# Two context half-blocks of a pair of heads joined into one, with three half buffers of turned probabilities

## The chip, the cores and the metric

The kernel runs on one core of a Trainium2 chip. The metric is device time in microseconds (us). The kernel before took 1151.44 us, the median of three runs (1148.74, 1151.47 and 1151.44). Engines are named as in the profile: PE is TensorE's matrix product, PEld its loading of weights, DVE is VectorE, ACT is ScalarE, POOL is GpSimd and SP is SyncE.

## The reference

One block of a network on 8 sequences of 512 tokens with 128 features: a layer norm, then self-attention with 16 heads of 64 and a bias by relative position, and beside it a mixture of experts (31 routed experts, the best 3 for each token, and a shared one). Both are added to the input. The change touches the attention alone:

```python
q = (hidden_states @ Wq).reshape(B, S, H, dh)          # the same for k and v
scores = jnp.einsum('bqhd,bkhd->bhqk', q, k) * scale + position_bias
probs = jax.nn.softmax(scores, axis=-1)
ctx = jnp.einsum('bhqk,bkhd->bqhd', probs, v).reshape(B, S, H * dh)
attn_output = ctx @ Wo
...
x = x + _L0_attn_ref(xn, ...) + _L0_ffn_ref(xn, ...)
```

## The kernel before

Each engine has its own program, written out by hand; the engines meet only at semaphores. A sequence is a *batch* i (0 to 7), and two heads are a *pair* hp (0 to 7), numbered p = 8 i + hp through the whole run. A pair takes eight *steps* k = 0 to 7: two heads times four tiles of 128 queries. Batches 0 and 1 run *early*, with the routing beside them; then the routed experts are computed; then batches 2 to 7 run. The order in each program is fixed: an engine that waits holds up everything behind it in its own program.

What one step m (with k = m mod 8) is on each engine:

- PE (`attend` of the tensor program): two products of 512 columns give the scores of 128 queries against 512 keys (L1179 with the high part of the queries, L1180 with the low part), into one of two score banks. Then it turns the probabilities of the step three earlier, four transposes of 128x128 (`turn_probs`, L1089). Between these two, in steps 1 and 5, stands `attend_half` (L1109): the context of one half of the *previous* pair, sixteen products of 256 columns with 64 weight columns each, two heads alternating. Further: in step 0 the output projection of the pair before (`mix`, L1120), in step 2 the reciprocal sums of the softmax are turned (`turn_shares`, four transposes, L1096), in step 3 the next keys are projected, in step 4 values (in most pairs), in step 6 queries (each three products, L1012 to L1014).
- DVE: a shift of the scores (L668 clears a column, L669 adds the bias and finds the minimum), and after it: in step 0 the reciprocal of the sums and their spreading (L502, L507); in step 1 `low_queries`, the low part of the next pair's queries, two operations (L485), read out of a projection bank; in steps 2 and 3 `double_queries`, two copies each (L492, L493), which put the high part of the next pair's queries into both halves of the partitions for one head; in step 5 values and `low_keys` (two operations, L497); in step 7 the context times the sums (`context`, L513).
- ACT: the exponential of the shifted scores (L848), then `gather_turned` (L823), which copies the probabilities turned in this step from PE's bank to the SBUF, where `attend_half` reads them.

The turned probabilities lie in two half buffers of the arena, `pT[:, 0]` and `pT[:, 1]`, one for products 0 to 3 and one for products 4 to 7 of a pair. The copy of a half's first product waits until the half before last has been attended (L822).

`turn_shares` writes the projection bank that `low_queries` reads. So PE waits there not only for the sums (`spread_ready`) but for `low_queries` of the next pair (`q_low_ready`, L1093 and L1094), which DVE issues in step 1, one step ahead of PE's step 2:

```python
if k in (1, 5) and follows:
    attend_half(i if hp > 0 else i - 1, (hp - 1) % HP, k // 4)
...
if k == 2 and follows:
    turn_shares(p - 1, p + (2 if pair_after else 1))
```

Of the kernel before, what the change touches and what calls it, by code (L numbers as in the profile page):

```python
# [17 lines left out]
P = 128  # L18
B, S, D = 8, 512, 128
H, DH = 16, 64  # L20
HP = H // 2
QT = S // P
# [19 lines left out]
EARLY = 2  # L42
FREE = 8
PAIR = 2 * QT
# [5 lines left out]
def attention_moe(nc, x, Wq, Wk, Wv, Wo, table, ws1, bs1, ws2, bs2, expert_rows, Be2, Wr, br, onehot, out):  # L50
    ctx = ExitStack()
    with ctx:
        def sb(name, shape, dt=F32):
            return ctx.enter_context(nc.sbuf_tensor(name, shape, dt))
# [36 lines left out]
        def part_of_arena(first, count):  # L91
            return arena[:, first * S:(first + count) * S]
# [10 lines left out]
        spread = part_of_arena(RING, 1).rearrange("p (t a d) -> p t a d", t=QT, a=2)  # L103
        v = [part_of_arena(first, QT).rearrange("p (t d) -> p t d", t=QT) for first in (8, 24)]
        pT = part_of_arena(16, 2 * QT).rearrange("p (g a t q) -> p g a t q", g=2, a=2, t=QT)
        ctxT = sb("ctxT", [P, 2, S])
        attT = sb("attT", [D, S])
        gatesT = sb("gatesT", [E, S])
# [17 lines left out]
        score_bank, turn_bank, proj_bank, ctx_bank, att_bank = bank[0:2], bank[2:4], bank[4:6], bank[6], bank[7]  # L126
# [89 lines left out]
        attended, ctx_ready, mixed, att_ready, att_turned, o_ready = map(sem, ("attended", "ctx_ready", "mixed", "att_ready", "att_turned", "o_ready"))  # L216
# [8 lines left out]
        def cnt(n):  # L225

            return n + FREE
# [18 lines left out]
        def half_of(a):  # L246

            return slice(a * DH, (a + 1) * DH)

        def where(m):  # L250

            return m // 2 % 2, m % PAIR // HALF * 2 + m % 2

        def tiles(ap):
            return ap.rearrange("p (t q) -> p t q", q=P)
# [210 lines left out]
        def _(dve):  # L466
# [22 lines left out]
            def double_queries(p, parity, a):  # L489
                dve.wait_ge(q_high_ready, cnt(p + 1))  # L490
                dve.wait_ge(scored, cnt(PAIR * (p - 1)))
                w.tensor_copy(q_high[half_of(0), parity, a, :], q_own[half_of(a), :])  # L492
                w.tensor_copy(q_high[half_of(1), parity, a, :], q_own[half_of(a), :]).then_inc(q_ready, 1)  # L493

            def low_keys(p, parity, a):
                dve.wait_ge(k_high_ready, cnt(2 * p + a + 1))
                w.tensor_tensor(keys[half_of(1 - a), parity, a, :], proj_bank[1][half_of(a), :], keys[half_of(a), parity, a, :].bitcast(F32),  # L497
                                ALU.subtract).then_inc(k_ready, 1)
# [158 lines left out]
            def attend(i, early, first, last):  # L657
                next_values = not last and not (early and not first)
                for m in range(SCORES):
                    hp, k, n, (a, qt) = m // PAIR, m % PAIR, SCORES * i + m, where(m)  # L660
                    p, u, parity = HP * i + hp, 2 * hp + a, hp % 2
                    follows, pair_after = hp > 0 or not first, hp < HP - 1 or not last
# [33 lines left out]
                        double_queries(1, 1, m // 7)  # L696
                    if k == 1 and pair_after and follows:
                        low_queries(p + 1, 1 - parity)
                    if k in (2, 3) and pair_after and follows:
                        double_queries(p + 1, 1 - parity, k - 2)  # L700
                    if begins:
                        route(hp, k)
                    if k == 5 and pair_after:
                        for b in range(2):
                            low_keys(p + 1, 1 - parity, b)
                    if k == 7 and follows:
                        context(p - 1, 1 - parity)
                    if not first and m == PAIR + 1:
# [61 lines left out]
            for c in range(B):  # L770
# [3 lines left out]
                if 2 <= c < 5:  # L774
                    k, wx = c - 2, (wq, wk, wv)[c - 2]
# [24 lines left out]
        def _(act):  # L800
# [17 lines left out]
            def gather_turned(i, m):  # L818
                half, n, (a, qt) = m // HALF, SCORES * i + m, where(m)
                act.wait_ge(turned, cnt(n + 1))  # L820
                if m % HALF == 0:
                    act.wait_ge(attended, cnt(2 * HP * i + half - 1))  # L822
                a_.copy(pT[:, half % 2, a, :, m % 2 * P:(m % 2 + 1) * P],  # L823
                        turn_bank[m % 2][:, :].rearrange("p (k q) -> p k q", k=QT)).then_inc(pT_ready, 1)

            def copy_shares(p):
# [172 lines left out]
        def _(pe):  # L999
# [99 lines left out]
            def attend_half(i, hp, part):  # L1099
                p = HP * i + hp  # L1100
                pe.wait_ge(pT_ready, cnt(PAIR * p + HALF * (part + 1)))
                if part == 0:
                    pe.wait_ge(ctx_ready, cnt(p))
                    pe.wait_ge(v_ready, cnt(V_COUNT * i + (4 if hp < HP // 2 else V_COUNT)))
                rows = slice(part * S // 2, (part + 1) * S // 2)
                for kt in range(QT):
                    for a in range(2):
                        h = 2 * hp + a
                        last = T.matmul(ctx_bank[half_of(a), rows], v[h * 2 // H][:, kt, h % (H // 2) * DH:(h % (H // 2) + 1) * DH], pT[:, part, a, kt, :],  # L1109
                                        start=kt == 0, stop=kt == QT - 1)  # L1110
                last.then_inc(attended, 1)

# [53 lines left out]
            def attend(i, first, last, early=False):  # L1166
                next_values = not last and not (early and not first)
                for m in range(SCORES):
# [15 lines left out]
                    if restarts and m in (1, 2):  # L1184
                        pe.wait_ge(ye_ready, cnt(GROUPS - LAG + m))
                        project_values(i, m - 1, p + 2, p, p + 1)
                    if k in (1, 5) and follows:
                        attend_half(i if hp > 0 else i - 1, (hp - 1) % HP, k // 4)
                    if m >= TURN_LAG:
                        turn_probs(i, m - TURN_LAG)  # L1190
                    elif not first:
                        turn_probs(i - 1, SCORES + m - TURN_LAG)
# [158 lines left out]
```

## Time and profile before

| | us |
|---|---|
| median of three runs | 1151.44 |
| profiled execution, its own time | 1149.53 |
| profiled execution, span of the core | 1147.9 |
| PE busy in it | 1093.5 (95%) |
| DVE busy | 866.6 (75%) |
| ACT busy | 876.3 (76%) |
| POOL busy | 306.9 (27%) |

The profile is of one execution, and its span leaves out 1.6 us at the ends. PE's busy time counts overlapping products once each time they are in flight, so 95% doesn't say that PE can't be faster. TensorE's clock stood at its full level in all forty slices of the page. A time in the rows is counted from the start of the span.

### The profile page before, as it was taken

The numbers are of one execution on the slowest core, as the hardware profiler recorded it, in microseconds if no ns is written. First come the engines' busy times: TensorE is split into PE (matmuls) and PEld (weight loads), VectorE is DVE, ScalarE is ACT, GpSimd is POOL, SyncE is SP. The second block draws the span as 40 slices with busy tenths as digits, with TensorE's granted clock in tenths as the row PEclk, the third lists the DMA queues.
The fourth block names the chain that finished last, engine by engine and source line by source line (L and its number), as shares of the span: only waits on it lengthen the run. The fifth ranks groups of instructions, "written<-read, shape, count | busy, mean of one in ns | idle before, by whom it ended". The sixth has DMA issues, their size and how long they took to land.

```text
span 1147.9 us, 22538 instructions
## 1 busy us (share of the span) xinstructions
PE 1093.5 (95%) x6997; PEld 785.8 (68%) x6997; DVE 866.6 (75%) x2705; ACT 876.3 (76%) x2033; POOL 306.9 (27%) x342
## 2 busy tenths in 40 slices
PE   5879999999899999989999999999999999999997
PEld 2566666777679977656776767666776777677764
DVE  6688997777755588877877777778777777778773
ACT  4866877788856688777887878877887778887884
POOL 2200047777011166770610042002400070002000
PEclk9999999999999999999999999999999999999999
DMA  7690002214167721110200010000100020000000
GB/s 224 225 413 23 1 29 68 89 65 157 42 179 218 212 72 54 47 51 8 67 10 1 1 54 25 1 1 24 54 1 1 21 57 1 1 1 22 1 1 10
DMA packets 67698, 72.71 MB, mean 63 GB/s; under 512 B 6465, under 2 KB 55392, under 8 KB 67456
## 3 DMA queue, kind: packets, MB, share of 16 engines
q1 hardware_dynamic: 38000, 37.68, 10.0%
q0 software_dynamic: 8224, 19.41, 5.7%
q10 hardware_dynamic: 21360, 14.21, 4.0%
q8 instruction: 59, 0.97, 0.3%
q14 instruction: 55, 0.45, 0.1%
HBM read 41.34 MB, written 29.93 MB: 62 GB/s over the span
## 4 chain that ended last, share of the span: by engine, by line
PE 85%; DVE 6%; issue 4%; DMA 2%; ACT 2%; SPq 0%; DVEq 0%; ACTq 0%
PE bank L1109 20%; PE bank L1089 19%; PE bank L1180 9%; PE bank L1179 9%; PE bank L1120 6%; PE bank L1012 4%; PE bank L1014 4%; PE bank L1013 3%; PE bank L1258 3%; PE bank L1266 2%; PE bank L1096 2%; DVE ctxT L513 2%; PE bank L1249 1%; DMA shared_outputs<-arena 1%; PE bank L1119 1%
## 5 line engine op out<-in xcount | busy, mean ns | idle before, releaser
L848 ACT ACTIVATE arena<-arena,zmin 128x512 f32<-128x512 f32 x512 | 371.4, 725 | 140.5 <-DVE zmin L669 135.3
L669 DVE CUSTOM_DVE_ANT_0 arena<-bank,strip 128x512 f32<-128x512 f32 x512 | 350.7, 688 | 105.8 <-issue 95.1
L823 ACT COPY arena<-bank 128x512 f32<-128x512 f32 x512 | 294.4, 576 | 64.9 <-PE bank L1089 58.2
L1089 PE MATMUL bank<-mirror,arena 128*128 128x128 f32 x2048 | 315.1, 277 | 13.0 <-ACT arena L823 12.9
L1089 PEld LDWEIGHTS bank<-mirror,arena 128*128 128x128 f32 x2048 | 241.2, 140 | 121.7 <-ACT arena L848 40.3
L1179 PE MATMUL bank<-keys,q_high 128*128 128x512 f32 x512 | 247.4, 483 | 4.7 <-DVE zmin L669 3.1
L1109 PE MATMUL bank<-arena 128*64 128x256 f32 x2048 | 248.8, 385 | 1.3 <-DVE arena L536 1.3
L1109 PEld LDWEIGHTS bank<-arena 128*64 128x64 f32 x2048 | 136.0, 136 | 103.8 <-issue 42.0
L1180 PE MATMUL bank<-keys,q_low 128*128 128x512 f32 x512 | 202.7, 396 | 0.0
L441 POOL TENSOR_TENSOR xin_rest<-xr,xin_rest 128x512 f32<-128x512 f32 x8 | 10.2, 1281 | 414.2 <-DVE o L529 414.2
L1179 PEld LDWEIGHTS bank<-keys,q_high 128*128 128x128 f32 x512 | 96.9, 189 | 29.9 <-issue 20.8
L1180 PEld LDWEIGHTS bank<-keys,q_low 128*128 128x128 f32 x512 | 97.5, 190 | 22.4 <-issue 14.1
L437 POOL DMA_INDIRECT picked<-expert_outputs,slot_b x96 | 93.2, 971 | 34.0 <-issue 29.2
L848 ACT ACTIVATION_READ_ACCUMULATOR arena<-arena,zmin 128x1 f32 x512 | 97.8, 191 | 0.0
L497 DVE TENSOR_TENSOR keys<-bank,keys 64x512 fp32r<-64x512 f32 x128 | 88.1, 688 | 12.2 <-ACT keys L816 8.5
L485 DVE SCALAR_TENSOR_TENSOR q_low<-bank,q_own 64x512 fp32r<-64x512 f32 x128 | 87.8, 686 | 3.7 <-ACT q_own L811 2.8
L668 DVE MEMSET zmin<- 128x1 f32 x512 | 30.2, 59 | 68.5 <-PE bank L1180 63.4
L816 ACT CAST keys<-bank 64x512 fp32r<-64x512 f32 x128 | 74.5, 582 | 1.6
L1120 PE MATMUL bank<-ctxT,wo 128*128 128x512 f32 x128 | 69.7, 627 | 3.3 <-DVE ctxT L513 1.8
L403 POOL DMA_INDIRECT expert_slots<-xr,slot_of x48 | 47.8, 997 | 82.8 <-DVE slot_of L598 68.4
L493 DVE CAST q_high<-q_own 64x512 fp32r<-64x512 f32 x128 | 59.7, 467 | 1.7
L492 DVE CAST q_high<-q_own 64x512 fp32r<-64x512 f32 x128 | 56.0, 438 | 2.1
(175 smaller groups left out, 1335.6 us busy)
## 6 DMA issues: line engine op xcount, KB each, us to landing
expert_slots<-picked SPq DMA_DIRECT2D x16, 512.0 KB, 13.1
picked<-expert_slots SPq DMA_DIRECT2D x32, 256.0 KB, 3.2
expert_outputs<-arena ACTq DMA_DIRECT2D x32, 256.0 KB, 3.5
strip<-bias_by_position SPq DMA_DIRECT2D x16, 448.0 KB, 7.7
xr<-normalised POOLq DMA_DIRECT2D x12, 256.0 KB, 3.3
arena<-in_expert_rows_dram ACTq DMA_DIRECT2D x1, 2698.5 KB
arena<-_attn_hidden_states_dram SPq DMA_DIRECT2D x8, 256.0 KB, 6.8
normalised<-arena SPq DMA_DIRECT2D x2, 1024.0 KB, 6.5
```

The source lines that it names most:

```text
L437: g.indirect_dma_start(out=picked[:, t, k, :], out_offset=None, in_=expert_dram[:, :], in_offset=bass.IndirectOffsetOnAxis(ap=slot_b[:, t, ...
L485: last = w.scalar_tensor_tensor(reversed_rows(q_low[own, parity, a, :]), tiles(proj_bank[0][own, :]), -SCALE, reversed_rows(q_own[own, :]. ...
L497: w.tensor_tensor(keys[half_of(1 - a), parity, a, :], proj_bank[1][half_of(a), :], keys[half_of(a), parity, a, :].bitcast(F32), ALU.subtra ...
L669: w.tensor_tensor_reduce(out=probs[:, m % RING, :], in0=score_bank[m % 2][:, :], in1=strip[:, u, (QT - 1 - qt) * P:(QT - 1 - qt) * P + S], ...
L816: a_.copy(keys[half_of(a), parity, a, :], proj_bank[1][half_of(a), :]).then_inc(k_high_ready, 1)
L823: a_.copy(pT[:, half % 2, a, :, m % 2 * P:(m % 2 + 1) * P], turn_bank[m % 2][:, :].rearrange("p (k q) -> p k q", k=QT)).then_inc(pT_ready, 1)
L848: a_.activation(tile, tile, ACT.Exp, bias=zmin[:, k:k + 1], scale=-1.0, accum_out=psums[:, parity, qt, a:a + 1]).then_inc(exped, 1)
L1089: last = T.transpose(turn_bank[m % 2][:, kt * P:(kt + 1) * P], probs[:, m % RING, kt * P:(kt + 1) * P], mirror[:, :])
L1109: last = T.matmul(ctx_bank[half_of(a), rows], v[h * 2 // H][:, kt, h % (H // 2) * DH:(h % (H // 2) + 1) * DH], pT[:, part, a, kt, :], star ...
L1120: T.matmul(att_bank[:, :], wo[:, hp, :], ctxT[:, hp % 2, :], start=hp == 0, stop=hp == HP - 1).then_inc(mixed, 1)
L1179: T.matmul(score_bank[m % 2][:, :], q_high[:, parity, a, rows], keys[:, parity, a, :], start=True, stop=False)
L1180: T.matmul(score_bank[m % 2][:, :], q_low[:, parity, a, rows], keys[:, parity, a, :], start=False, stop=True).then_inc(scored, 1)
```

## The change

In batches 2 to 7 both halves of a pair's context are issued in step 5, one behind the other, and nothing in step 1. Since the first half's probabilities are now read later, batches 2 to 7 get three half buffers (`pT_ring`, 12 rows of the arena in place of 8), used in turn, and the copy of a half's first product waits for the half three before it. On DVE the two doublings of the next pair's queries move: from step 2 to step 3, and from step 3 to step 5, where the second stands behind the two operations of `low_keys`. Batches 0 and 1 stay as they are.

```diff
         pT = part_of_arena(16, 2 * QT).rearrange("p (g a t q) -> p g a t q", g=2, a=2, t=QT)
+        pT_ring = part_of_arena(12, 3 * QT).rearrange("p (g a t q) -> p g a t q", g=3, a=2, t=QT)
...
+        def half_buffer(p, part):
+
+            if p < EARLY * HP:
+                return pT[:, part, :, :, :]
+            return pT_ring[:, (2 * (p - EARLY * HP) + part) % 3, :, :, :]
...
-                    if k in (2, 3) and pair_after and follows:
+                    if early and k in (2, 3) and pair_after and follows:
                         double_queries(p + 1, 1 - parity, k - 2)
+                    if not early and k == 3 and pair_after and follows:
+                        double_queries(p + 1, 1 - parity, 0)
                     if begins:
                         route(hp, k)
                     if k == 5 and pair_after:
                         for b in range(2):
                             low_keys(p + 1, 1 - parity, b)
+                    if not early and k == 5 and pair_after and follows:
+                        double_queries(p + 1, 1 - parity, 1)
...
                 if m % HALF == 0:
-                    act.wait_ge(attended, cnt(2 * HP * i + half - 1))
-                a_.copy(pT[:, half % 2, a, :, m % 2 * P:(m % 2 + 1) * P],
+                    act.wait_ge(attended, cnt(2 * HP * i + half - (1 if i < EARLY else 2)))
+                a_.copy(half_buffer(HP * i + m // PAIR, half % 2)[:, a, :, m % 2 * P:(m % 2 + 1) * P],
...
-                    if k in (1, 5) and follows:
+                    if early and k in (1, 5) and follows:
                         attend_half(i if hp > 0 else i - 1, (hp - 1) % HP, k // 4)
+                    if not early and k == 5 and follows:
+                        for part in range(2):
+                            attend_half(i if hp > 0 else i - 1, (hp - 1) % HP, part)
```

How the order of instructions moves, in pair 3 of batch 4 (p = 35). The numbers of lines are those of each kernel's own text: L1179, L1180, L1089, L1096 and L1109 of before are L1190, L1191, L1100, L1107 and L1120 of the changed kernel.

PE before, steps 1 and 2: scores (L1179, L1180), the first half of the context (L1109), turned probabilities (L1089), scores, turned probabilities, turned sums (L1096).

```order
L1179 MATMUL bank<-keys,q_high 128x512 [waits shifted]
L1180 MATMUL bank<-keys,q_low 128x512
L1109 MATMUL bank<-arena 64x256 [waits v_ready,ctx_ready,pT_ready]
L1109 MATMUL bank<-arena 64x256 x7
L1089 MATMUL bank<-mirror,arena 128x128 [waits pT_ready,exped]
L1089 MATMUL bank<-mirror,arena 128x128 x3
L1179 MATMUL bank<-keys,q_high 128x512 [waits shifted,k_ready,q_ready]
L1180 MATMUL bank<-keys,q_low 128x512
L1089 MATMUL bank<-mirror,arena 128x128 [waits pT_ready,exped]
L1089 MATMUL bank<-mirror,arena 128x128 x3
L1096 MATMUL bank<-mirror,arena 128x128 [waits q_low_ready,spread_ready]
```

PE in the changed kernel, the same two steps:

```order
L1190 MATMUL bank<-keys,q_high 128x512 [waits shifted]
L1191 MATMUL bank<-keys,q_low 128x512
L1100 MATMUL bank<-mirror,arena 128x128 [waits pT_ready,exped]
L1100 MATMUL bank<-mirror,arena 128x128 x3
L1190 MATMUL bank<-keys,q_high 128x512 [waits shifted,k_ready,q_ready]
L1191 MATMUL bank<-keys,q_low 128x512
L1100 MATMUL bank<-mirror,arena 128x128 [waits pT_ready,exped]
L1100 MATMUL bank<-mirror,arena 128x128 x3
L1107 MATMUL bank<-mirror,arena 128x128 [waits q_low_ready,spread_ready]
```

The context is gone from between the scores of step 1 and the turned sums of step 2; the wait of the turned sums for `q_low_ready` is the same.

DVE before, from the second operation of `low_queries` (step 1, L485) to the doubling of step 3: the shifts are L668 and L669, the doublings L492 and L493.

```order
L485 SCALAR_TENSOR_TENSOR q_low<-bank,q_own 64x4x128
L668 MEMSET zmin 128x1 [waits turned,scored]
L669 ISA arena,zmin<-bank,strip 128x512
L669 ISA zmin 128x1
L492 COPY q_high<-q_own 64x512 [waits scored,q_high_ready]
L493 COPY q_high<-q_own 64x512
L668 MEMSET zmin 128x1 [waits turned,scored]
L669 ISA arena,zmin<-bank,strip 128x512
L669 ISA zmin 128x1
L492 COPY q_high<-q_own 64x512 [waits scored,q_high_ready]
L493 COPY q_high<-q_own 64x512
```

DVE in the changed kernel, the end of step 3 (the first doubling, L499 and L500) and steps 4 and 5, where the second stands behind values (L543) and keys (L504):

```order
L499 COPY q_high<-q_own 64x512 [waits scored,q_high_ready]
L500 COPY q_high<-q_own 64x512
L675 MEMSET zmin 128x1 [waits turned,scored]
L676 ISA arena,zmin<-bank,strip 128x512
L676 ISA zmin 128x1
L675 MEMSET zmin 128x1 [waits turned,scored]
L676 ISA arena,zmin<-bank,strip 128x512
L676 ISA zmin 128x1
L543 COPY arena<-bank 128x512 [waits attended,v_projected]
L504 TENSOR_TENSOR keys<-bank,keys 64x512 [waits k_high_ready] x2
L499 COPY q_high<-q_own 64x512 [waits scored,q_high_ready]
L500 COPY q_high<-q_own 64x512
```

Both doublings have moved later; the order of `low_queries` behind the shift of step 1 has not.

## Rows read from the trace of the kernel before

**Rows 1.** The page: span, and busy time of each engine.
```profile
span 1147.9 us, 22538 instructions
PE 1093.5 (95%) x6997; PEld 785.8 (68%) x6997; DVE 866.6 (75%) x2705; ACT 876.3 (76%) x2033; POOL 306.9 (27%) x342
```
**Rows 2.** The page: the chain that ended last, by engine.
```profile
PE 85%; DVE 6%; issue 4%; DMA 2%; ACT 2%; SPq 0%; DVEq 0%; ACTq 0%
```
**Rows 3.** Windows: length, busy by engine, clock, DMA; batch 2, then batch 4.
```profile
401.00:524.00 123.00, 117.23 (x737) 83.38 (x737) 99.19 (x283) 97.85 (x225) 82.69 (x83) 1.00 0.20 54
...
646.45:768.98 122.53, 121.23 (x772) 85.83 (x771) 95.40 (x292) 97.83 (x227) 21.51 (x21) 1.00 0.07 19
```
**Rows 4.** Timeline, p = 35, steps 1 to 3: start, us, instruction, idle before.
```profile
695.38 0.40 PE L1180 MATMUL bank<-keys,q_low 128*128 128x512 f32 x1
...
695.71 1.95 PE L1109 MATMUL bank<-arena 128*64 128x256 f32 x16
...
695.83 0.69 DVE L669 CUSTOM_DVE_ANT_0 arena<-bank,strip 128x512 f32<-128x512 f32 x1 [0.50 <-issue]
...
696.44 1.39 DVE L485 SCALAR_TENSOR_TENSOR q_low<-bank,q_own 64x512 fp32r<-64x512 f32 x2
...
698.00 0.48 PE L1179 MATMUL bank<-keys,q_high 128*128 128x512 f32 x1
...
698.78 0.06 DVE L668 MEMSET zmin<- 128x1 f32 x1 [0.96 <-PE bank L1180]
...
698.99 0.60 PE L1096 MATMUL bank<-mirror,arena 128*128 128x128 f32 x4
...
699.34 0.47 PE L1179 MATMUL bank<-keys,q_high 128*128 128x512 f32 x1
```
**Rows 5.** Timeline, p = 35, steps 5 and 6.
```profile
702.85 0.40 PE L1180 MATMUL bank<-keys,q_low 128*128 128x512 f32 x1
...
703.18 1.95 PE L1109 MATMUL bank<-arena 128*64 128x256 f32 x16
...
704.62 1.41 DVE L497 TENSOR_TENSOR keys<-bank,keys 64x512 fp32r<-64x512 f32 x2
...
705.47 0.47 PE L1179 MATMUL bank<-keys,q_high 128*128 128x512 f32 x1
...
705.78 0.39 PE L1180 MATMUL bank<-keys,q_low 128*128 128x512 f32 x1
...
706.25 0.06 DVE L668 MEMSET zmin<- 128x1 f32 x1 [0.21 <-PE bank L1180]
...
706.37 0.47 PE L1012 MATMUL bank<-xnT,wq 128*128 128x512 f32 x1
```
**Rows 6.** The chain in order of time: blocks of context, start and us.
```profile
318.58 3.60 PE bank L1109 x32
...
910.45 1.88 PE bank L1109 x16
```
**Rows 7.** Timeline at the end of batch 1: the turned sums wait.
```profile
315.56 1.39 DVE L485 SCALAR_TENSOR_TENSOR q_low<-bank,q_own 64x512 fp32r<-64x512 f32 x2
...
317.09 0.63 PE L1096 MATMUL bank<-mirror,arena 128*128 128x128 f32 x4 [0.41 <-DVE q_low L485]
```
**Rows 8.** Doublings on DVE and GpSimd's work: timelines of batches 2 and 3.
```profile
463.82 4.13 POOL L448 TENSOR_TENSOR xin_rest<-xin_rest,picked 128x512 f32<-128x512 f32 x3 [0.16 <-POOL picked L443]
...
465.40 1.41 DVE L493 CAST q_high<-q_own 64x512 fp32r<-64x512 f32 x1
...
552.01 2.76 POOL L443 TENSOR_TENSOR picked<-picked,gate_b 128x1536 f32<-128x1536 f32 x1
```
**Rows 9.** One line's instructions, from 524 us on: ns min/median/max.
```profile
L493 DVE CAST q_high<-q_own x78: 421/423/466, 530.4 to 1113.4; 64x512 fp32r<-64x512 f32 x78
```
**Rows 10.** Windows around a fall of the clock in batch 0: length, busy, clock, DMA.
```profile
54.00:67.00 13.00, 7.43 (x38) 5.41 (x36) 8.95 (x27) 5.31 (x14) 0.00 (x0) 1.00 1.04 411
...
67.00:72.00 5.00, 4.43 (x17) 3.65 (x17) 3.76 (x21) 3.83 (x10) 0.35 (x1) 0.66 1.03 419
```

More of the change, by code:

```diff
@@ L1108, in attend_half @@
                         h = 2 * hp + a
-                        last = T.matmul(ctx_bank[half_of(a), rows], v[h * 2 // H][:, kt, h % (H // 2) * DH:(h % (H // 2) + 1) * DH], pT[:, part, a, kt, :],
+                        last = T.matmul(ctx_bank[half_of(a), rows], v[h * 2 // H][:, kt, h % (H // 2) * DH:(h % (H // 2) + 1) * DH], half_buffer(p, part)[:, a, kt, :],
                                         start=kt == 0, stop=kt == QT - 1)
```

## Prediction

> **What bounds the kernel now.** I read the page first, then the windows by batch, then the timeline of one pair, and the chain last. On the page the reader is to see one engine far ahead: PE has 1093.5 of 1147.9 us [rows 1], and 85% of the chain is PE [rows 2]. In a batch from the third on PE is busy 121 of 122.5 us, while DVE has 95 and ACT 98 [rows 3]. So PE sets the pace, and an edit is worth what it takes from PE's program, unless it makes PE wait. Batch 4 is the type; batches 3 to 6 repeat it, and within it I take p = 35 (14.97 us) as the type of a pair.
>
> In the timeline of steps 1 to 3 [rows 4] the reader is to see two things. First, what a half block of context costs PE: from the second score product of step 1 (695.38) to the scores of step 2 (698.00) are 2.62 us; in step 6, which has no block, the same way to what follows the transposes is 0.59 us (705.78 to 706.37) [rows 5]. So a half block costs 2.03 us, not its 1.88 [rows 6]: the rest is a pause on the way in and out. Second, what DVE does beside it: the shift of step 1 starts at 695.83, as soon as the scores are there (DVE sat idle 0.50 us for them), then come the two operations of `low_queries`, 696.44 to 697.83. The turned sums on PE, which wait for these, start at 698.99. They come 1.16 us after the release, so the wait costs nothing today; but the block of 2.03 us stands between, and it is the cover.
>
> **The change part by part.** No instruction is added or removed; all is order and place.
>
> *One block in place of two (a gain).* In the new step 5, PE runs 32 products. A block of 32 takes 3.60 us where one of 16 takes 1.88 [rows 6], so step 5's way from the second score product to the next scores grows from 2.62 (702.85 to 705.47 [rows 5]) by 1.72 to 4.34, and step 1's falls from 2.62 to 0.59. That is 4.93 in place of 5.24: 0.31 us a pair. Batches 2 to 7 have 48 pairs, the first has no pair before it: 47 times 0.31 = 14.6 us. From below: only 2 x 1.88 - 3.60 = 0.16 a pair, 7.5 us, if the pauses outside the block stay.
>
> *The cover of `low_queries` is gone (a loss).* PE now reaches the turned sums 2.03 us sooner, at 696.96 on the clock of [rows 4]. DVE can't be sooner: its shift of step 1 already starts when the scores come, and these are not moved by the change. `low_queries` still ends at 697.83. What the release itself takes is in the trace once, at the end of batch 1, where no block stands before the turned sums: `low_queries` ends at 316.95, and the sums start 0.14 later, with "0.41 <-DVE q_low" beside them [rows 7]. Here that gives 697.97, a wait of 1.01 us, and transposes that start on an idle engine take 0.63 in place of 0.60 [rows 7, 4]: 1.04 us. Behind this wait stand all of PE's program, so the scores of step 3, the key projection, the values, the block; and for their scores DVE and ACT wait. Nothing gives the time back, since PE has no gap in steps 3 to 6 that could shrink. `low_queries` is in every pair but the last, and pair 0 of batch 2 has no turned sums: 46 times 1.04 = 47.8 us. The 46 are alike: in batches 3 to 7 the distance is 1.12 to 1.16 us, in one pair 0.97; in pair 1 of batch 2 it is 0.61, so there 0.5 us more. From below: released at once, 0.87 x 46 = 40.0. From above: a release twice as long, 1.18 x 46 = 54.3. I take the row, since it is the same two instructions.
>
> *The doublings.* The first moves from step 2 to step 3, 0.85 us on DVE [rows 9]. In step 2 DVE sat idle 0.96 us before the shift [rows 4]; it will now shift at once and wait in step 3 instead. The queries are asked for in step 0 of the next pair, some 7 us on. The second goes behind `low_keys` in step 5. There DVE had 0.21 us left before the shift of step 6 [rows 5]; the block is 1.72 longer and the doubling 0.85, so 1.08 are left. I cost both at nothing; without that cover it would be 0.85 a pair, as the shift of step 6 would come late.
>
> One place has less cover. In pair 1 of batches 3 to 7 GpSimd sums the experts' rows (the product of 2.76 us at 552.01, and three additions behind it) just where the second doubling now stands. Beside such work a doubling's copy took 1.41 us [rows 8], against a median of 0.42 [rows 9]: 2.0 us for two, 0.9 over the cover. But PE asks for the shift of step 6 two steps later, where about that much is left, so I take 0.2 us five times, 1.0, and keep 0 and 10 as ends. The Trainium skill, "SBUF — State Buffer", section "Who interferes with whom", says that a copy of this kind and a GpSimd instruction exclude each other, and whichever comes second waits for the whole of the other. By that the copy could stand behind the whole product, 2.76 us, and the sum would have up to 2 us more in each of five pairs; the row's 1.41 beside additions agrees in kind, and the end of 10 us above holds both.
>
> *Three half buffers.* The copy of a half's first product waits for a half attended earlier: for products 0 to 3 one from the pair before, for products 4 to 7 (copied in step 7) the first half of the block of step 5, done some 3 us before. No wait, no cost. In batch 2 the waits are other ones: PE is busy 4.0 us less there than in batch 4 [rows 3], around doublings that GpSimd slows; as all of them move, these 4 us may vanish or double. I take no change, and +-4.
>
> **Sum.** -14.6 + 47.8 + 0.5 + 1.0 = +34.7 us on the profiled execution's 1149.53, so 1184.2. The median of the three runs stands 1.9 above the profiled one, which gives **1186 us**, 3.0% slower. A steady pair should go from 14.97 to 15.70 us.
>
> The ends: 1149.5 + 1.9 + 40.0 - 14.6 - 4 = 1173, and 1151.4 + 54.3 - 7.5 + 4 + 10 = 1212.
>
> **Rivals.**
> - *The wait is hidden: faster, 1137 us.* If `low_queries` came 0.87 us sooner after the scores of step 1, PE would find it done, and the gain of 14.6 would stand alone: 1151.4 - 14.6. That decides at 697.83 against 696.96. For it: PE is the bound everywhere, and the total of DVE leaves 27 us a batch. Against: the totals don't help, since DVE is idle just before that shift [rows 4] and does nothing but the shift and `low_queries` between; and the trace shows this very wait where the cover is missing [rows 7].
> - *The two cancel: within 0.3%.* It needs a wait of 0.25 to 0.4 us a pair, so a distance of 1.7 where the rows have 1.16.
> - *ACT comes late too: slower still, 1209 us.* After the wait, steps 3 and 4 run close together: ACT has to finish two exponentials, two copies and the copy of the turned sums before the values of step 4 can use that bank. If it came 0.5 us late there, half of the wait of step 2, that is 46 x 0.5 = 23 on top. For it: ACT has the second largest load [rows 3]. Against: it is idle a fifth of the time.
> - *The clock falls: 1264 us.* In batch 0, after a window in which PE was busy 7.43 of 13 us, the granted clock was 0.66 over the next 5 us, so 1.7 us lost [rows 10]. Once a pair that is 78 us more. Against: in batch 2 PE also waits, and the clock is 1.00 [rows 3]; here it waits 1 us in 15.7. The Trainium skill, "TensorE: Matmul & The Clock Gate", section "Part 4: PE-mode transpose", says that transposes don't count as work for the gate as products do; by that the transposes around the wait would not help to keep the clock, but the trace has the same transposes at 1.00.
>
> **How the numbers follow.** Forecast 0.82, hidden 0.05, cancel 0.03, ACT late 0.08, clock 0.02. The forecast's own range is 1173 to 1212, though it needs several upper ends at once to pass 1200, so I give **1173 to 1203**; it leaves out the hidden case, the clock and about two thirds of the late ACT. The kernel's measurements tell about 0.3% (3.5 us) from no change: faster 0.05, same 0.03, slower 0.92.
>
> **What would show it.** In the profile after: the turned sums start 0.1 to 0.2 us after the end of `low_queries` in nearly every pair of batches 2 to 7, with a wait of about 1 us named after that line in the list of waits (some 46 us in all); the block of 32 in some 3.6 us; a steady pair of 15.7 us; the chain with more DVE than 6%, through the shift of step 1 and `low_queries`; doublings in step 5 that no one waits for, but slow in pair 1. I am wrong if the turned sums don't wait, or if PE waits elsewhere for ACT or for the shift of step 6, or if the granted clock is under 1.00 in those batches.

## The result, and the profile after

The changed kernel takes 1182.05 us (median of 4 runs, 1181.87 to 1184.05), the kernel before in the same session 1150.62 (4 runs, 1148.74 to 1151.47): 1.0281 times as long, 95% interval 1.0265 to 1.0297. The forecast was 1186, the range 1173 to 1203. The profiled execution took 1181.87, with a span of 1180.3.

The page after, beside [rows 1, 2]: busy times and the chain by engine.

```profile
span 1180.3 us, 22538 instructions
PE 1091.9 (93%) x6997; PEld 793.6 (67%) x6997; DVE 868.8 (74%) x2705; ACT 870.6 (74%) x2033; POOL 306.1 (26%) x342
PE 75%; DVE 12%; issue 7%; ACT 4%; DMA 1%; DVEq 0%; SPq 0%; ACTq 0%
```

No engine works longer than before: PE has the same 6997 products and 1.6 us less of busy time, and yet the span is 32.4 us longer. The lost time is idle time of PE. In the chain DVE has gone from 6% to 12%.

The list of waits of PE after (waits in total, times, longest):

```profile
PE bank L1107 <- DVE q_low L492: 37.4, 47, 1.0
PE bank L1100 <- ACT arena L834: 12.9, 24, 1.0
...
PEld bank L1107 <- issue: 47.2, 47, 1.2
```

L1107 is the turned sums, L492 `low_queries`. 46 of the 47 waits are new, one in every pair of batches 2 to 7 that has them; the other is the old one at the end of batch 1 [rows 7]. PE's own entry, 37.4, counts each wait from the end of the transposes before it, in the timeline below 0.85. The load of the weights for the same transposes (PEld) stood 47.2 us, a little over 1.0 each, against 47.8 in the sum. The timeline shows one of them. Pair p = 35 after, steps 1 and 2, then steps 5 and 6, for comparison with [rows 4, 5]:

```profile
707.12 0.39 PE L1191 MATMUL bank<-keys,q_low 128*128 128x512 f32 x1
707.56 0.69 DVE L676 CUSTOM_DVE_ANT_0 arena<-bank,strip 128x512 f32<-128x512 f32 x1 [0.49 <-issue]
707.71 0.48 PE L1190 MATMUL bank<-keys,q_high 128*128 128x512 f32 x1
708.17 1.39 DVE L492 SCALAR_TENSOR_TENSOR q_low<-bank,q_own 64x512 fp32r<-64x512 f32 x2
709.70 0.63 PE L1107 MATMUL bank<-mirror,arena 128*128 128x128 f32 x4 [0.85 <-DVE q_low L492]
710.09 0.47 PE L1190 MATMUL bank<-keys,q_high 128*128 128x512 f32 x1
...
713.60 0.40 PE L1191 MATMUL bank<-keys,q_low 128*128 128x512 f32 x1
713.92 3.67 PE L1120 MATMUL bank<-arena 128*64 128x256 f32 x32
716.70 0.42 DVE L499 CAST q_high<-q_own 64x512 fp32r<-64x512 f32 x1
717.94 0.47 PE L1190 MATMUL bank<-keys,q_high 128*128 128x512 f32 x1
718.72 0.06 DVE L675 MEMSET zmin<- 128x1 f32 x1 [1.17 <-PE bank L1191]
```

PE now goes from the scores of step 1 to those of step 2 in 0.59 (707.12 to 707.71), as there is no block. DVE does what it did: shift, then `low_queries` until 709.56. The sums start 0.14 later. From the scores of step 2 to those of step 3 it takes 2.38 us (707.71 to 710.09) where [rows 4] has 1.34. Step 5 takes 4.34 from its second score product to the next scores, the block in it 3.67.

The starts of the first score product of every step, subtracted, show the whole of it. These are worked out from the timelines of all the kernels tried (each name stands again at its experiment below); us per step of pair 35, then the pair:

```
step                  0     1     2     3     4     5     6     7    pair
before              1.77  3.25  1.34  1.67  1.60  2.85  1.66  0.82  14.97
after               1.77  1.22  2.38  1.67  1.60  4.58  1.68  0.82  15.71
e1_doublings        2.24  3.25  1.34  1.67  1.60  2.85  1.67  0.82  15.45
e8_second           2.08  3.25  1.33  1.68  1.60  2.85  1.67  0.82  15.28
e9_dbl34_before     1.77  3.25  1.34  1.68  1.60  2.85  1.67  0.82  14.97
e2_block            1.77  1.22  2.38  1.69  1.61  4.57  1.68  0.82  15.73
e3_ring             1.77  3.25  1.34  1.68  1.60  2.85  1.67  0.82  14.97
e4_ctxbank          1.77  1.22  1.34  1.83  2.24  4.57  1.68  0.82  15.47
e5_ctx_low2         1.77  1.22  1.34  1.83  1.60  4.57  1.68  0.82  14.81
e6_low0             1.77  1.22  1.55  2.56  1.60  4.57  1.68  0.82  15.77
e7_dbl34            1.77  1.22  1.33  1.84  1.59  4.58  1.68  0.82  14.82
```

After against before: -2.03, +1.04, +1.73, and nothing in the other steps beyond 0.02. The windows of batches 2 and 4 after (length, busy by engine, clock, DMA), beside [rows 3]:

```profile
403.03:526.87 123.84, 116.00 (x738) 84.31 (x737) 94.98 (x283) 96.41 (x225) 82.56 (x83) 1.00 0.19 54
655.25:783.61 128.36, 120.47 (x772) 86.83 (x771) 96.57 (x292) 96.91 (x227) 21.42 (x21) 1.00 0.06 18
```

Batch 4 takes 5.83 us more and batch 2 only 0.91 (122.93 before, from its first scores to the next batch's). The granted clock is 1.00, the level of 2.4 GHz, in both.

### The profile page after: what moved, and what is told of

The parts are those of the page before. It is cut to its first block, busy times and chain, and to the rows that moved or that the text cites. A ratio compares the mean times of both kernels' runs of the same rounds, so it can differ in the third digit from the quotient of the medians.

```text
span 1180.3 us, 22538 instructions
## 1 busy us (share of the span) xinstructions
PE 1091.9 (93%) x6997; PEld 793.6 (67%) x6997; DVE 868.8 (74%) x2705; ACT 870.6 (74%) x2033; POOL 306.1 (26%) x342
## 4 chain that ended last, share of the span: by engine, by line
PE 75%; DVE 12%; issue 7%; ACT 4%; DMA 1%; DVEq 0%; SPq 0%; ACTq 0%
PE bank L1120 18%; PE bank L1100 15%; PE bank L1190 7%; PE bank L1191 7%; PE bank L1131 5%; DVE q_low L492 5%; PE bank L1023 3%; PE bank L1025 3%; PE bank L1024 3%; PE bank L1107 3%; PE bank L1272 3%; PE bank L1280 2%; DVE ctxT L520 2%; DVE arena L676 1%; PE bank L1263 1%
## 5 line engine op out<-in xcount | busy, mean ns | idle before, releaser
L1100 PE MATMUL bank<-mirror,arena 128*128 128x128 f32 x2048 | 312.6, 275 | 13.1 <-ACT arena L834 12.9
L1100 PEld LDWEIGHTS bank<-mirror,arena 128*128 128x128 f32 x2048 | 244.2, 140 | 113.3 <-issue 33.9
L1190 PE MATMUL bank<-keys,q_high 128*128 128x512 f32 x512 | 247.5, 483 | 2.7 <-DVE keys L504 1.6
L1120 PE MATMUL bank<-arena 128*64 128x256 f32 x2048 | 240.1, 385 | 1.8 <-DVE arena L543 1.8
L1120 PEld LDWEIGHTS bank<-arena 128*64 128x64 f32 x2048 | 140.8, 137 | 94.5 <-issue 28.4
L1191 PE MATMUL bank<-keys,q_low 128*128 128x512 f32 x512 | 202.6, 396 | 0.0
L1190 PEld LDWEIGHTS bank<-keys,q_high 128*128 128x128 f32 x512 | 97.0, 190 | 27.9 <-issue 18.9
L1191 PEld LDWEIGHTS bank<-keys,q_low 128*128 128x128 f32 x512 | 97.7, 191 | 22.8 <-issue 14.1
L504 DVE TENSOR_TENSOR keys<-bank,keys 64x512 fp32r<-64x512 f32 x128 | 88.1, 688 | 11.4 <-ACT keys L827 7.6
L492 DVE SCALAR_TENSOR_TENSOR q_low<-bank,q_own 64x512 fp32r<-64x512 f32 x128 | 87.8, 686 | 3.7 <-ACT q_own L822 2.8
L1107 PE MATMUL bank<-mirror,arena 128*128 128x128 f32 x256 | 39.7, 278 | 37.4 <-DVE q_low L492 37.4
L500 DVE CAST q_high<-q_own 64x512 fp32r<-64x512 f32 x128 | 62.3, 487 | 1.7
```

Of the source, the lines that this page charges most:

```text
L492: last = w.scalar_tensor_tensor(reversed_rows(q_low[own, parity, a, :]), tiles(proj_bank[0][own, :]), -SCALE, reversed_rows(q_own[own, :]. ...
L1100: last = T.transpose(turn_bank[m % 2][:, kt * P:(kt + 1) * P], probs[:, m % RING, kt * P:(kt + 1) * P], mirror[:, :])
L1107: last = T.transpose(proj_bank[0][:, t * P:(t + 1) * P], spread[:, t, :, :].rearrange("p a d -> p (a d)"), mirror[:, :])
L1190: T.matmul(score_bank[m % 2][:, :], q_high[:, parity, a, rows], keys[:, parity, a, :], start=True, stop=False)
L1191: T.matmul(score_bank[m % 2][:, :], q_low[:, parity, a, rows], keys[:, parity, a, :], start=False, stop=True).then_inc(scored, 1)
```

## The experiments

Ratios are to runs of the kernel before in the same session, with 95% intervals.

**The three parts, each alone.** Doublings alone moved (e1_doublings):

```diff
-                    if k in (2, 3) and pair_after and follows:
-                        double_queries(p + 1, 1 - parity, k - 2)
+                    if early and k in (2, 3) and pair_after and follows:
+                        double_queries(p + 1, 1 - parity, k - 2)
+                    if not early and k == 3 and pair_after and follows:
+                        double_queries(p + 1, 1 - parity, 0)
...
+                    if not early and k == 5 and pair_after and follows:
+                        double_queries(p + 1, 1 - parity, 1)
```

> Before, with the doublings alone moved (step 3 and, behind the keys, step 5 in batches 2 to 7); context in steps 1 and 5 and two half buffers as before. Theory (the cover of low_queries): the block of step 1 still stands ahead of the turned sums, so no wait there. The doubling of step 5 takes 0.85 us where 0.21 were free, the shift of step 6 comes 0.6 late, and PE asks for it two steps later: 1151 to 1156 us, with some 0.5 to 1 us more in pair 1 of five batches, where GpSimd slows the copies. Rival (the loss is the moved doublings): 1175 to 1182 us, nearly all of the loss. Rival (the long block starves DVE and ACT): 1151 us, no change.

Measured: 1193.86 us, ratio 1.035 (1.0296 to 1.0404), the largest miss of the study: slower than the whole change, and outside the range of the theory and of both rivals. The next run (e2_block) keeps the block and the three buffers and puts both doublings back in steps 2 and 3.

> The changed kernel with the doublings back in steps 2 and 3: the block of 32 in step 5 and three half buffers alone. Theory (cover): the turned sums wait for low_queries in 46 or 47 pairs as in the changed kernel, PE's idle weight loads before them 45 to 50 us in all; what GpSimd costs in pairs 1 and 2 (0.66 us in each of five batches) goes: 1176 to 1182 us. Rival (doublings): 1137 to 1151 us. Rival (the long block starves the others): 1178 to 1184 us, but then with waits of PE in steps 6, 7 and 0, not before the turned sums.

Measured: 1177.90, ratio 1.022 (1.019 to 1.025), a steady pair of 15.72. PE waits for `low_queries` 47 times here too, 39.3 us in all, and steps 6, 7 and 0 are as before, so the rival of the long block that starves the others has none of its waits. The third (e3_ring) has the three half buffers alone (`half_buffer` and the wait of the copy), with the two blocks of before.

> Before, with three half buffers alone (12 rows of the arena, the copy waits for the half three before); context in steps 1 and 5, doublings in steps 2 and 3. Theory and both rivals: no wait of before stood there, so 1149 to 1153 us, a steady pair of 14.97. Should the other place in memory or the looser wait matter, it shows here alone.

Measured: 1149.99, ratio 0.9996 (0.9982 to 1.001), steady pair 14.97. So the block carries the loss, the buffers cost nothing, and the doublings cost some 43 us alone, but only 4 (1182.05 against 1177.90) behind the block. To see which of them it is, one run (e8_second) left the first in step 2 and moved the second from 3 to 5; another (e9_dbl34_before) moved the two to 3 and 4, by this edit:

```diff
-                    if k in (2, 3) and pair_after and follows:
+                    if early and k in (2, 3) and pair_after and follows:
                         double_queries(p + 1, 1 - parity, k - 2)
+                    if not early and k in (3, 4) and pair_after and follows:
+                        double_queries(p + 1, 1 - parity, k - 3)
```

> The kernel before with one edit: the first doubling stays in step 2, the second goes from step 3 to step 5, behind low_keys; the block stays in two halves. The earlier run with both doublings moved cost 43 us where none was expected. Theory A (the doubling behind low_keys under a half block of 1.9 us is what costs: it makes the shift of step 6 late, and ScalarE and the transposes of the next step 0 behind it; which of the earlier slots it leaves does not matter): again 1184 to 1197, steady pair 15.25 to 15.45. Rival B (it was the first doubling, which left step 2 for step 3, whose slot makes the shift of step 4 late): 1149 to 1155.

> The kernel before with one edit: the two doublings stand in steps 3 and 4 in place of 2 and 3; the block stays in two halves. Theory A (what the moved doublings cost alone was the place in step 5; in steps 3 and 4 VectorE has room, since it was idle 0.51 us ahead of the shift of step 5 and 0.96 ahead of that of step 2): 1145 to 1151, 1148 likeliest, steady pair 14.97. Rival B (any later place makes a shift late): over 1158, steady pair over 15.2. The difference from the best kernel so far (1140 us, the same doublings, with the block of 32, the turned sums in the context bank and low_queries in step 2) is then what these three are worth together: theory A expects 7 to 9 us.

Measured: 1194.94, ratio 1.0398 (1.0368 to 1.0428), and 1146.40, ratio 0.9972 (0.9958 to 0.9985). The place in step 5 is the cost; steps 3 and 4 are as good as 2 and 3, and better by 3.1 in batch 2 (119.85 against 122.93). The timeline of the kernel with the second doubling moved, from step 6 of one steady pair into step 0 of the next, shows how:

```profile
726.56 0.39 PE L1184 MATMUL bank<-keys,q_low 128*128 128x512 f32 x1
...
726.73 0.42 DVE L492 CAST q_high<-q_own 64x512 fp32r<-64x512 f32 x1
727.16 0.42 DVE L493 CAST q_high<-q_own 64x512 fp32r<-64x512 f32 x1
727.72 0.69 DVE L669 CUSTOM_DVE_ANT_0 arena<-bank,strip 128x512 f32<-128x512 f32 x1
728.45 0.72 ACT L852 ACTIVATE arena<-arena,zmin 128x512 f32<-128x512 f32 x1 [1.34 <-DVE zmin L669]
729.17 0.56 ACT L827 COPY arena<-bank 128x512 f32<-128x512 f32 x1
729.88 0.63 PE L1093 MATMUL bank<-mirror,arena 128*128 128x128 f32 x4 [0.44 <-ACT arena L827]
```

In the kernel before the shift of step 6 starts 0.54 after the start of its second score product (705.78 in [rows 5]):

```profile
706.32 0.69 DVE L669 CUSTOM_DVE_ANT_0 arena<-bank,strip 128x512 f32<-128x512 f32 x1
```

Here it stands behind the doubling and starts 1.16 after that product. The exponential, ACT's copy and PE's transposes of step 0 follow one another, and step 0 takes 2.08 in place of 1.77. In the changed kernel the block of 3.67 lets DVE finish first: there the shift's clear column waited 1.17 for the scores.

That is 0.31 in a steady pair; the rest of the loss lies in a few others. Pair 1 of batches 3 to 7 takes 18.14 (16.26 before) and pair 2 takes 16.92 to 17.10 (14.97), pair 6 of batches 3 to 6 takes 16.83 (15.48), pair 7 of batches 4 and 6 takes 17.83 (16.23), and batch 2 takes 132.16 (122.93). Batch 2's worst place, with the windows around it (length, busy, clock):

```profile
428.87 2.75 POOL L443 TENSOR_TENSOR picked<-picked,gate_b 128x1536 f32<-128x1536 f32 x1 [0.25 <-DMA picked<-expert_outputs,slot_b]
428.94 2.97 DVE L493 CAST q_high<-q_own 64x512 fp32r<-64x512 f32 x1
432.05 0.69 DVE L669 CUSTOM_DVE_ANT_0 arena<-bank,strip 128x512 f32<-128x512 f32 x1
432.89 0.77 PE L1183 MATMUL bank<-keys,q_high 128*128 128x512 f32 x1 [3.08 <-DVE zmin L669]
...
427.00:430.00 3.00, 2.81 (x18) 2.18 (x16) 2.99 (x3) 0.84 (x3) 2.73 (x3) 1.00 0.08 22
430.00:433.50 3.50, 0.61 (x2) 0.50 (x2) 3.42 (x8) 0.72 (x2) 3.26 (x3) 0.81 0.00 0
433.50:438.00 4.50, 4.37 (x12) 2.14 (x12) 1.98 (x8) 3.43 (x10) 3.47 (x4) 0.50 0.01 4
```

A copy of 0.42 took 2.97 beside GpSimd's product, PE stood 3.08 us for the shift behind it, and then the granted clock was 0.50, the level of 1.2 GHz, for 4.5 us in which PE was busy.

The clock fell in pair 2 of batches 3 to 7 too. PE stood 1.64 us for the shift at the end of pair 1 and 0.62 for ACT's copy soon after; here batch 4:

```profile
696.40 0.47 PE L1183 MATMUL bank<-keys,q_high 128*128 128x512 f32 x1 [1.64 <-DVE zmin L669]
...
698.40:701.40 3.00, 3.00 (x8) 1.21 (x8) 1.49 (x6) 2.04 (x6) 1.95 (x5) 0.50 0.63 183
```

With both doublings moved (e1_doublings) PE stood as long in the same place, and the clock fell in pair 2 of batches 3, 5 and 7 (17.04 to 17.11) but not of batches 4 and 6 (15.51 and 15.57, granted clock 1.00). So a fall costs some 1.5 us, and the length of the pause alone doesn't tell whether it comes.

**Taking the wait of the turned sums away (e4_ctxbank).** In the changed kernel the sums of pairs 16 to 62 go to the bank that holds the context, which `low_queries` doesn't read. The block then waits until ACT has copied the sums, as it writes the same bank, and the turning of the next batch's tokens, which keeps the old bank, waits for `low_queries` (neither line is shown).

```diff
-                pe.wait_ge(q_low_ready, cnt(queries))
+                if in_context(p):
+                    pe.wait_ge(ctx_ready, cnt(p))
+                else:
+                    pe.wait_ge(q_low_ready, cnt(queries))
...
-                    last = T.transpose(proj_bank[0][:, t * P:(t + 1) * P], ...
+                    last = T.transpose(shares_bank(p)[:, t * P:(t + 1) * P], ...
```

> The changed kernel with the turned sums of pairs 16 to 62 written into the bank of the context, which is free from step 7 to step 5; they wait for the context two pairs before and no longer for low_queries, and the block of step 5 waits until ACT has copied the sums out. Theory (cover): the wait of 1.04 us before the turned sums goes in 46 pairs; some of it comes back in step 4, where the transposes need ACT's copy that follows an exponential that follows low_queries on DVE, by my count 0.3 to 0.5 us a pair: 1138 to 1158 us, forecast 1152. With no such second wait it would be 1182 - 47 = 1135. Rival (the long block starves DVE and ACT): 1175 to 1182 us, since the block stands as it is.

Measured: 1174.57, ratio 1.0197 (1.0151 to 1.0242). The forecast of 1152 missed, and the time lies next to the range of the rival, the long block that starves the others. The steps say otherwise: 5, 6, 7 and 0 are as in the changed kernel. Step 2 is back at 1.34, but steps 3 and 4 have grown by 0.16 and 0.64:

```profile
706.16 1.39 DVE L500 SCALAR_TENSOR_TENSOR q_low<-bank,q_own 64x512 fp32r<-64x512 f32 x2
706.68 0.60 PE L1119 MATMUL bank<-mirror,arena 128*128 128x128 f32 x4
707.69 0.69 DVE L684 CUSTOM_DVE_ANT_0 arena<-bank,strip 128x512 f32<-128x512 f32 x1
708.42 0.73 ACT L867 ACTIVATE arena<-arena,zmin 128x512 f32<-128x512 f32 x1 [0.85 <-DVE zmin L684]
709.14 0.56 ACT L842 COPY arena<-bank 128x512 f32<-128x512 f32 x1
709.85 0.63 PE L1109 MATMUL bank<-mirror,arena 128*128 128x128 f32 x4 [0.35 <-ACT arena L842]
```

The sums (L1119) start at 706.68, in the middle of `low_queries`, and wait no more. But the shift of step 2 stands behind `low_queries` on DVE; the exponential, the copy that empties the bank for turned probabilities and the transposes of step 4 are late in turn. A wait had hidden behind the wait. If that is so, `low_queries` must leave step 1 itself, without standing ahead of a shift that PE needs soon. Two runs moved it: the first (e5_ctx_low2) from the kernel just shown to step 2, behind that shift; the second (e6_low0) in the changed kernel to step 0, ahead of the shift of step 1. The edit of the first, whose line in the second has 0 in place of 2:

```diff
-                    if k == 1 and pair_after and follows:
+                    if k == (1 if early else 2) and pair_after and follows:
                         low_queries(p + 1, 1 - parity)
```

> The run before this one (turned sums in the context bank, without a wait for low_queries) left 15.46 us a pair: the wait went from the turned sums to the transposes of step 4, since low_queries also makes the shift of step 2 late, and behind it the exponential and the gather. Here low_queries stands on VectorE one step later, behind the shift of step 2, in batches 2 to 7. Theory A (it is the place of low_queries on VectorE alone that makes TensorE wait, through the sums first and through the shift after that): no wait is left in steps 2 to 4, a steady pair takes 14.6 to 14.75 us and the time is 1132 to 1148, 1138 likeliest. Rival B (the block of 32 itself, or the GpSimd work beside it, costs more than the trace shows): a pair stays above 15.2 us and the time at 1160 to 1175. Rival C (the wait only moves on to the shift of step 3 and the transposes of step 5): 14.9 to 15.2 us, 1148 to 1160.

> The changed kernel with one edit: low_queries stands on VectorE in step 0, behind the sums of the spread tile, in place of step 1. The turned sums keep their bank and their wait. Theory A (VectorE has no slack in steps 0 to 2, so whatever stands before the shifts is paid): the turned sums find their bank free and wait no more, but the shift of step 1 is late by about 0.9 us, and TensorE waits for it, or for ScalarE behind it, in steps 3 and 4; a steady pair takes about 15.4 us, the time is 1160 to 1177, 1169 likeliest. Rival B (VectorE had enough slack and the loss of the change was only this order): 14.7 us a pair, 1137 to 1145. Rival C (slower than the changed kernel, since ScalarE's exponential is late in two steps): over 1185.

Measured: 1146.47, ratio 0.9961 (0.9945 to 0.9977), and 1188.66, ratio 1.0322 (1.0298 to 1.0346). In step 2 the loss is gone: the same block, 28 us faster than one step earlier. The time lies inside the theory's range, near its upper end, as step 3 keeps 1.83 and a pair 14.81, where the theory had no wait left and 14.6 to 14.75. In step 0 the theory's 1169 missed and its rival on ScalarE came true:

```profile
714.93 1.38 DVE L492 SCALAR_TENSOR_TENSOR q_low<-bank,q_own 64x512 fp32r<-64x512 f32 x2
716.45 0.69 DVE L676 CUSTOM_DVE_ANT_0 arena<-bank,strip 128x512 f32<-128x512 f32 x1
717.19 0.72 ACT L859 ACTIVATE arena<-arena,zmin 128x512 f32<-128x512 f32 x1 [1.28 <-DVE zmin L676]
717.91 0.56 ACT L834 COPY arena<-bank 128x512 f32<-128x512 f32 x1
718.62 0.63 PE L1100 MATMUL bank<-mirror,arena 128*128 128x128 f32 x4 [0.68 <-ACT arena L834]
```

The shift of step 1 is late, and by the same three links the transposes of step 3. The list of waits of that kernel names ScalarE where the changed kernel named `low_queries`:

```profile
PE bank L1100 <- ACT arena L834: 45.0, 72, 2.0
...
PE bank L1107 <- DVE q_low L492: 2.5, 7, 0.7
```

**A version that beats both (e7_dbl34).** The first of those two kernels, with the doublings in steps 3 and 4 by the edit shown above:

> As the kernel with the turned sums in the context bank and low_queries in step 2, and besides the two doublings stand in steps 3 and 4 in place of 3 and 5. Theory A (in pair 1 of batches 3 to 7 the second doubling collides in step 5 with GpSimd's sums of the experts' rows and costs 0.7 us and more there; in step 4 it meets no GpSimd work and TensorE has slack): 4 to 7 us faster than that kernel, 1131 to 1134. Rival B (a doubling in step 4 makes the shift of that step late, and with it the transposes of step 6): slower than that kernel by 0.2 to 0.6 us a pair, 1148 to 1166.

Measured: 1140.18, ratio 0.9903 (0.9879 to 0.9926), 6.3 us faster than with the doubling in step 5, as the first theory had it; its 1131 to 1134 was reckoned from the other kernel's forecast of 1138. The place was only in part the one it named: of the 1.3 us that each of batches 3 to 6 gains, pair 1 has 0.59 and pair 7 0.53, and batch 2 gains 3.7. Against the kernel before with the same doublings (1146.40) it has the block, the context bank and the place of `low_queries`: these are worth some 6 us, where 7 to 9 were expected; a steady pair is 0.15 shorter.

## Why the prediction came out as it did

- *One block in place of two, -0.31 a pair.* As worked out: step 1 gave 2.03 and step 5 took 1.73, so 0.30. But it was not to be had in full even where no long wait was left: in the two fastest kernels with the block step 3 is 0.16 longer, and a pair gains 0.15. There the transposes of step 3 start 0.14 after ACT's copy has emptied their bank (697.93 + 0.57 = 698.50, with `low_queries` in step 2):

```profile
697.93 0.57 ACT L842 COPY arena<-bank 128x512 f32<-128x512 f32 x1
...
698.64 0.63 PE L1109 MATMUL bank<-mirror,arena 128*128 128x128 f32 x4
```

  The forecast named no such wait, and its case "the wait is hidden" had the 0.31 whole: the 1137 given for it was some 7 us (47 x 0.16) too low.
- *The cover of `low_queries`, +1.04 a pair.* Right in size, number and place: 1.04 in step 2, 46 times, with a release of 0.14. That no engine gives it back in steps 3 to 6 is in the table.
- *The doublings at nothing.* Right for the steady pair, because of the block: with them back in the old steps (15.72) and moved (15.71) the pair is the same. It was wrong for pair 7 of batches 3 to 6, which takes 16.51 with the block alone and 16.97 in the changed kernel: behind the next batch's tokens in pair 6 the second doubling comes late, and step 0 of pair 7 keeps 2.2 where the block alone has 1.77. The aside on what they cost without the cover, 0.85 a pair, was wrong in its form. A steady pair loses 0.31 by the second alone, as part of the lateness is taken up on the way to PE, and the rest of the 43 us comes from few pairs, GpSimd and the clock. That 46 times 0.85 is 39, near the 43, is chance.
- *GpSimd in pair 1, +0.2 five times.* Mis-sized: after 16.26 and 14.97 before, pairs 1 and 2 take 17.16 and 16.20, and of that 0.17 and 0.49 are more than the 0.73 and 0.74 of a steady pair. So it is 0.66 a batch, 3.3 in all; the place is pair 1 of batch 4:

```profile
683.05 2.75 POOL L450 TENSOR_TENSOR picked<-picked,gate_b 128x1536 f32<-128x1536 f32 x1
...
684.62 1.46 DVE L499 CAST q_high<-q_own 64x512 fp32r<-64x512 f32 x1
...
685.97 4.07 POOL L455 TENSOR_TENSOR xin_rest<-xin_rest,picked 128x512 f32<-128x512 f32 x3 [0.17 <-POOL picked L450]
686.10 1.44 DVE L500 CAST q_high<-q_own 64x512 fp32r<-64x512 f32 x1
...
689.84 0.63 PE L1100 MATMUL bank<-mirror,arena 128*128 128x128 f32 x4 [0.61 <-ACT arena L834]
```

  The first copy came when 1.18 of the product were left and ended 0.28 after the product; the second came behind the start of the additions and lasted a little longer than one of them (4.07 / 3 = 1.36). The Trainium skill, "SBUF — State Buffer", section "Who interferes with whom", says that whoever comes first of such a pair holds the shared ports for its whole instruction. The rows agree, here and in the 2.97 above, which ended 0.29 after the product of 2.75. The prediction read the 1.41 of [rows 8] as the price of a copy "beside additions", but there too it was what was left of one addition (4.13 / 3 = 1.38 long) and a little more: the price is what is left of the other's instruction.
- *Three half buffers at nothing.* Right; shown alone.
- *Batch 2 unchanged, +-4.* Too narrow by a little. By the steady terms it should have lost 5.6 (seven pairs of 0.73 and the 0.5); it lost 0.9, so 4.7 were gained. The pairs in which GpSimd slows a doubling got shorter: pair 4 from 16.07 to 15.73, pair 6 from 18.80 to 15.92. The block alone had 125.62 in this batch and the whole change 123.84, so the doublings' new place is worth some 1.8 of it. The other 3 lie in pair 6, which with the block alone takes 16.71.
- *A term that was missing: pair 6.* The sum gave every pair 0.73, but pair 6 of batches 3 to 6 went from 15.48 to 15.47. Before, its last step took 1.47 us, and PE waited behind it (here pair 6 of batch 4):

```profile
749.71 0.69 DVE L479 TENSOR_TENSOR xnT<-bank,xnT 128x512 fp32r<-128x512 f32 x1 [1.72 <-ACT xnT L806]
750.43 1.41 DVE L497 TENSOR_TENSOR keys<-bank,keys 64x512 fp32r<-64x512 f32 x2
751.87 0.69 DVE L669 CUSTOM_DVE_ANT_0 arena<-bank,strip 128x512 f32<-128x512 f32 x1
752.72 0.47 PE L1179 MATMUL bank<-keys,q_high 128*128 128x512 f32 x1 [0.41 <-DVE zmin L669]
```

  In this pair DVE also takes the next batch's tokens (L479) ahead of `low_keys`, and the shift of step 6 comes late. In the changed kernel the longer block lets DVE catch up, and that step takes 0.82. The same cover that carried the doublings paid here, 3 us over the run, and the prediction, which took p = 35 as the type of all pairs, didn't look.
- *The 1.9 from the profiled execution to the median.* It didn't come again: the profiled execution after is within 0.2 us of its median.

Batches 2 to 7 together lost 30.3 us, where the sum had 34.7; pair 6 and batch 2 made it smaller, GpSimd larger. In the profiled executions batches 0 and 1 differ by 2.6 more, in code that the change leaves alone; batch 0 takes about 134 or 136 us in kernels that share it, so no part of the change is behind that. The 1186 stands 4 us over the measured 1182.05: 4.4 too much in batches 2 to 7 and the 1.9, less the 2 us that batch 0 happened to take longer. That part of the nearness is luck.

Of the rivals, "hidden" and "cancel" fell with the wait seen. The distance of 1.7 that "cancel" was said to need leaves the release of 0.14 out; with it, it is 1.8 to 1.9, further still from 1.16. "ACT comes late" did not happen in the changed kernel (steps 3 and 4 at 1.67 and 1.60), but it was near: in all four experiments that move `low_queries` or the bank of the sums, a step grows in which the transposes follow ACT's copy (by 0.16 to 0.89 us in the table). "The clock falls" did not happen either, with 1.00 in batches 2 to 7; where the doublings alone were moved, it did, behind pauses such as those of 1.64 and 3.08 us, and at some 1.5 us a time behind the shorter, near the 1.7 of that rival. (The forty slices of the page before tell only that each had 0.9 or more on average: the fall in [rows 10] lies within one.)

What stays open: what the 2.03 us of the half block's way hold beyond its 1.88 busy, how the 3 us of batch 2 that aren't the doublings' come about in its pair 6, and why the clock fell behind some pauses of 1.64 us and not behind others.

## What to carry to other kernels

Work of the bounding engine that is moved was also cover for the engines beside it: before moving it, list what they finish under it, and give each a new cover or a new place. When one wait is taken away, follow the same late instruction along every queue behind it (here shift, exponential, copy, transposes), since the next one may take most of the gain (here 0.80 of 1.04 us). A pair that stands for all hides the pairs that carry extra work; lay the steps of each kind of pair in a table before multiplying.

## What the runs showed of the hardware

A copy of 0.42 us on VectorE took 2.97 when it started 0.07 us after the start of a GpSimd product of 2.75, and 1.46 when it came 1.57 us after the start of one: both ended 0.28 to 0.29 us after the product. A pause of 3.08 us of TensorE was followed by 4.5 us at a granted clock of 0.50; then a score product took up to 1.42 us in place of 0.79 at that step. Pauses of 1.64 us, with 0.62 more soon after, were followed by a fall to 0.50 in all five batches of one kernel and in three of five of another. Behind the 46 waits of about 1 us in the changed kernel it stayed at 1.00.
